# Token attention on packed score rows, with its setup chain and its pairs in a new order

**Trace summary.** How to read it: one execution, slowest core, us unless ns; L and a number is a source line. 1 busy time by engine, 2 the same in 40 slices (tenths; PEclk the granted TensorE clock), 3 DMA queues, 4 the chain that set the end, 5 groups by cost and what they waited for, 6 DMA issues and landing times.

```text
span 527.9 us, 10316 instructions
## 1 busy us (share of the span) xinstructions
PE 397.3 (75%) x4151; PEld 272.7 (52%) x4152; DVE 276.3 (52%) x834; ACT 150.6 (29%) x316; POOL 98.1 (19%) x106
## 2 busy tenths in 40 slices
PE   9756779787767856989999999998934489888000
PEld 5634556564445543773677777776333322677000
DVE  1354492937446659955666666565355430376112
ACT  2215353525312113112445444444000000343000
POOL 2302020201023324203000000000110574000474
PEclk9667785989979976557999999999775679999555
DMA  8560000000090000006500000000100001232111
GB/s 305 223 248 18 3 2 2 4 5 19 15 219 2 1 1 0 16 15 255 255 5 1 4 6 5 5 6 5 34 0 0 19 25 37 71 99 71 35 40 35
DMA packets 19736, 27.84 MB, mean 53 GB/s; under 512 B 12680, under 2 KB 17416, under 8 KB 19048
## 3 DMA queue, kind: packets, MB, share of 16 engines
q1 hardware_dynamic: 16144, 23.86, 13.4%
q0 software_dynamic: 1536, 1.58, 1.3%
q10 hardware_dynamic: 2016, 1.84, 1.0%
HBM read 21.50 MB, written 6.03 MB: 52 GB/s over the span
## 4 chain that ended last, share of the span: by engine, by line
PE 56%; DVE 20%; issue 9%; POOL 6%; ACT 5%; DMA 2%; DVEq 1%; POOLq 0%; SPq 0%
PE bank L1230 47%; PE bank L1233 9%; POOL windows L510 4%; DVE q_sum L786 3%; POOL rstd L444 2%; DVE windows L1201 1%; DVE ln_parts L854 1%; DVE xT L871 1%; DVEq L1198 1%; ACT xT L724 1%; DVE ln_mv L860 1%; DVE sc_sb L809 1%; DVE sc_sb L813 1%; DVE head_buf L793 1%; DVE mx_sb L812 1%
## 5 line engine op out<-in xcount | busy, mean ns | idle before, releaser
L1230 PE MATMUL bank<-windows 65*64 65x64 f32 (+3 forms) x976 | 94.8, 266 | 2.7 <-DVE windows L1201 2.2
L1230 PEld LDWEIGHTS bank<-windows 65*64 65x64 f32 (+3 forms) x976 | 66.0, 153 | 4.9 <-ACT windows L720 3.5
L1230 PE MATMUL bank<-zero 128*64 128x512 f32 x104 | 53.6, 674 | 4.1 <-DVE hL L1186 2.3
L1098 DVE TENSOR_REDUCE xT<-bank 96x2 f32<-96x384 f32 (+1 forms) x48 | 26.5, 552 | 44.3 <-PE bank L1230 44.3
L689 ACT ACTIVATE head_buf<-head_buf 96x384 f32<-96x384 f32 x48 | 25.1, 523 | 64.4 <-DVE head_buf L1101 64.4
L444 POOL TENSOR_TENSOR rstd<-ln_v,mhalf 128x6 f32<-128x6 f32 x16 | 24.6, 1536 | 89.1 <-DVE ln_v L862 89.1
L1233 PE MATMUL bank<-w_tok,xT 128*128 128x128 f32 (+2 forms) x104 | 18.7, 318 | 24.0 <-DVE xT L871 12.8
L1230 PEld LDWEIGHTS bank<-zero 128*64 128x64 f32 x104 | 15.6, 156 | 38.5 <-issue 34.9
L1230 PE MATMUL bank<-xT 64*64 64x64 f32 (+2 forms) x192 | 32.8, 314 | 1.8 <-ACT xT L609 0.8
L510 POOL DMA_INDIRECT windows<-y_slots,addr x24 | 22.7, 946 | 57.2 <-DMA y_slots<-windows 50.2
L1233 PE MATMUL bank<-w_tok,windows 128*128 128x128 f32 (+1 forms) x184 | 29.2, 302 | 3.6 <-ACT xT L537 3.1
(11 more groups left out here) (208 smaller groups left out, 637.4 us busy)
## 6 DMA issues: line engine op xcount, KB each, us to landing
big<-in_x SPq DMA_DIRECT2D x4, 2048.0 KB, 13.0
big<-in_w_experts SPq DMA_DIRECT2D x1, 6144.0 KB, 18.2
x_slots<-zero SPq DMA_DIRECT2D x1, 1792.0 KB, 12.5
windows<-x_slots SPq DMA_DIRECT2D x14, 128.0 KB, 2.1
y_slots<-windows ACTq DMA_DIRECT2D x14, 128.0 KB, 1.7
w_ssm<-in_w_ssm SPq DMA_DIRECT2D x1, 448.0 KB, 8.4
hL<-tokens_in SPq DMA_DIRECT2D x2, 192.0 KB, 2.4
tokens_in<-hL SPq DMA_DIRECT2D x2, 192.0 KB, 1.8
```

The lines of the kernel that those rows point to most:

```text
L1098: link(red(S_max[:, n % 3, 0:heads], scores, AX.X, ALU.max))
L1230: return nc.tensor.matmul(out, lhsT, rhs, start=start, stop=stop, **kw)
```

**Starting point.**

| what | us |
|---|---|
| median of three runs (lowest, highest) | 530.08 (530.01, 533.28) |
| the profiled execution, its own time | 529.7 |
| span of its profile | 527.9 |
| TensorE matmuls busy | 397.3 (75%) |
| VectorE busy | 276.3 (52%) |
| ScalarE busy | 150.6 (29%) |
| GpSimd busy | 98.1 (19%) |
| mean granted TensorE clock | 0.821 of full speed |

**Reference program.**

```python
q = x.reshape(b, d, gw, GS, gh, GS).mean(axis=(3, 5))
qp = (q @ Wq.T + bq).reshape(b * n, 1, NH, dh).transpose(0, 2, 1, 3)
kp = (kv @ Wk.T + bk).reshape(b * n, L, NH, dh).transpose(0, 2, 1, 3)
vp = (kv @ Wv.T + bv).reshape(b * n, L, NH, dh).transpose(0, 2, 1, 3)
scores = jnp.einsum('bhqd,bhkd->bhqk', qp, kp) / jnp.sqrt(jnp.float32(dh))
ctx = jnp.einsum('bhqk,bhkd->bhqd', jax.nn.softmax(scores, axis=-1), vp)
out = q + ctx.transpose(0, 2, 1, 3).reshape(b * n, 1, d) @ Wo.T + bo
```

**Change tried.** First, the scores of two windows share 32 rows: the head queries are stored with 16 zero columns between the two windows of a pair of windows, so that a 32-column slice holds one window's queries in its first half or the other's in its second, and two matmuls accumulate both windows into one block. The softmax arrays become 128 x 512, one PSUM bank in place of two (pairs alternate between two banks), with four turns of probabilities in place of eight and 32 one-column bias matmuls in place of 128. To match, the query means are stored in another order and `add_queries` takes two instructions.

Second, the power chain moves to PSUM bank 7 and the lag chain to bank 3, and both are interleaved with the first pair's sums (`sums`), turns and queries.

Third, the order of the pairs changes on three engines. TensorE turns and scores pair p + 1 around the work of pair p and projects the values of pair p - 1 at the start of the next turn of the loop; the scan matrices of a layer come at the end of a turn. VectorE centres and normalises a pair without the means between. The fourth pair stands outside the loops of TensorE and ScalarE.

Layout, softmax and scores (small changes in GpSimd's waits, in the bank of a copy and in added waits are left out):

```diff
-        HEADS = 16 * WIN + 16
-        head_buf = sb("head_buf", [128, 2 * HEADS + 512 + 1024])
+        HEADS = 16 * WIN
+        PADDED = 24 * WIN
+        head_buf = sb("head_buf", [128, HEADS + PADDED + 512 + 1024])
         q_head = head_buf[:, 0:16 * WIN].rearrange("p (n j) -> p n j", j=16)
-        qk_sb = head_buf[:, HEADS:2 * HEADS]
-        qb_sb = sb("qb_sb", [128, 16])
-        sc_sb = sb("sc_sb", [128, 16, KWIN])
-        mx_sb = sb("mx_sb", [128, 16])
-        sm_sb = sb("sm_sb", [128, 16])
+        qk_sb = head_buf[:, HEADS:HEADS + PADDED]
+        qk_pairs = qk_sb.rearrange("p (u z h) -> p u z h", z=3, h=16)
+        qb_sb = sb("qb_sb", [128, 8])
+        sc_sb = sb("sc_sb", [128, 8, KWIN])
+        mx_sb = sb("mx_sb", [128, 8])
+        sm_sb = sb("sm_sb", [128, 8])
...
+            pool.memset(qk_pairs[:, :, 1, :], 0.0).then_inc(s["consts_set"], 1)
...
-                copy(qk_sb[:, 0:512], bank[4][:, :])
-                copy(qk_sb[:, 512:1024], bank[5][:, :]).then_inc(s["qk_ready"], 1)
+                for k in range(2):
+                    ins = copy(qk_pairs[:, 16 * k:16 * k + 16, 0:3:2, :],
+                               bank[4 + k][:, :].rearrange("p (u w h) -> p u w h", w=2, h=16))
+                ins.then_inc(s["qk_ready"], 1)
...
-                copy(qb_sb[:, :], bank[6][:, 64:80]).then_inc(s["qb_ready"], 1)
+                copy(qb_sb[:, :], bank[6][:, 64:72]).then_inc(s["qb_ready"], 1)
             def center(p):
                 if p:
                     dve.wait_ge(s["pT_ps"], p)
-                for k in range(2):
-                    ins = tt(sc_sb[:, 8 * k:8 * k + 8, :], bank[2 + k][:, :].rearrange("p (g k) -> p g k", k=64),
-                             qb_sb[:, 8 * k:8 * k + 8].unsqueeze(2).broadcast_to([128, 8, 64]), ALU.add)
-                link(ins)
+                link(tt(sc_sb[:, :, :], bank[2 + p % 2][:, :].rearrange("p (g k) -> p g k", k=64),
+                        qb_sb[:, :].unsqueeze(2).broadcast_to([128, 8, 64]), ALU.add))
                 link(red(mx_sb[:, :], sc_sb[:, :, :], AX.X, ALU.max))
-                tt(sc_sb[:, :, :], sc_sb[:, :, :], mx_sb[:, :].unsqueeze(2).broadcast_to([128, 16, 64]), ALU.subtract)\
+                tt(sc_sb[:, :, :], sc_sb[:, :, :], mx_sb[:, :].unsqueeze(2).broadcast_to([128, 8, 64]), ALU.subtract)\
                     .then_inc(s["centered"], 1)
             def normalise(p):
                 dve.wait_ge(s["exped"], p + 1)
...
             def spread_probabilities(p):
...
-                        ins = copy(pT_sb[64 * w:64 * w + 64, 16 * k:16 * k + 16, w, :],
-                                   bank[2 + k][64 * w:64 * w + 64, :].rearrange("p (c j) -> p c j", j=32)[:, :, 0:16])
+                    ins = copy(pT_sb[64 * w:64 * w + 64, :, w, :],
+                               bank[2 + p % 2][64 * w:64 * w + 64, :].rearrange("p (c j) -> p c j", j=16))
...
             def keyed_queries(p):
...
+                for t in range(4):
+                    for a in range(2):
+                        for j in range(4):
+                            u = 2 * (4 * t + j) + a
+                            mm(bank[6][32 * j:32 * j + 32, 64 + 2 * t + a:65 + 2 * t + a], head_buf[:, 32 * u:32 * u + 32], wt("tok_bk"))
...
-                mm(bank[5][:, :], wt("tok_Wk"), head_buf[:, 512:1024])
-                pe.wait_ge(s["consts_set"], 2)
-                for n, j, slot in slots():
-                    ins = mm(bank[6][32 * j:32 * j + 32, 64 + slot:65 + slot], head_buf[:, 16 * n:16 * n + 32], wt("tok_bk"))
-                ins.then_inc(s["qk_ps"], 1)
+                mm(bank[5][:, :], wt("tok_Wk"), head_buf[:, 512:1024]).then_inc(s["qk_ps"], 1)
             def scores(p):
...
-                if p:
...
-                    pe.wait_ge(s["pT_ready"], p)
-                for n, j, slot in slots():
-                    ins = mm(bank[2 + slot // 8][32 * j:32 * j + 32, 64 * (slot % 8):64 * (slot % 8) + 64],
-                             qk_sb[:, 16 * n:16 * n + 32], xw[p % 2][:, n, :])
+                pe.wait_ge(s["consts_set"], 1)
+                if p == 1:
+                    pe.wait_ge(s["rx_ready"], 6)
+                if p >= 2:
...
+                    pe.wait_ge(s["pT_ready"], p - 1)
+                for t in range(4):
+                    for a in range(2):
+                        for w in range(2):
+                            for j in range(4):
+                                c = 4 * t + j
+                                at, slot = 48 * (2 * c + a) + 16 * w, 2 * t + a
+                                ins = mm(bank[2 + p % 2][32 * j:32 * j + 32, 64 * slot:64 * slot + 64], qk_sb[:, at:at + 32],
+                                         xw[p % 2][:, 4 * c + 2 * w + a, :], start=w == 0, stop=w == 1, skip_group_check=True)
...
             def turn_probabilities(p):
...
-                for t in range(8):
-                    ins = transpose(bank[2 + t // 4][:, 128 * (t % 4):128 * (t % 4) + 128],
+                for t in range(4):
+                    ins = transpose(bank[2 + p % 2][:, 128 * t:128 * t + 128],
```

VectorE's order, with the functions that it calls (`extended` and `lags` are the two loops of the setup chain as functions):

```diff
+            def sums(p, rows):
+                dve.wait_ge(xs[p], 16)
+                for gw in rows:
...
+            def means(p, rows=range(8)):
+                link(sums(p, rows))
+                ts(q_mean[:, p, :].rearrange("p (g a w) -> p g w a", a=2, w=2),
+                   q_sum[:, :].rearrange("p (g w a) -> p g w a", a=2, w=2), 1.0 / KWIN, None, ALU.mult).then_inc(s["q_ready"], 1)
...
-            means(0)
+            extended(0)
+            extended(1)
+            sums(0, range(2))
+            extended(2)
+            dve.wait_ge(s["z_ready"], 4)
+            copy(r_lag[:, :, 0:L], Z[:, :, :, D]).then_inc(s["rx_ready"], 1)
+            dve.wait_ge(s["pow_ready"], 3)
+            copy(A6[:, :, :], pw[:, AT[6], :, 0, :]).then_inc(s["a6_ready"], 1)
+            sums(0, range(2, 4))
+            lags(0)
+            sums(0, range(4, 6))
+            lags(1)
+            means(0, range(6, 8))
+            lags(2)
             head_queries(0)
+            lags(3)
+            sums(1, range(4))
             key_bias(0)
-            means(1)
-            center(0)
-            normalise(0)
+            lags(4)
+            means(1, range(4, 8))
             for p in range(PAIRS):
+                center(p)
                 if p + 1 < PAIRS:
                     head_queries(p + 1)
+                normalise(p)
+                if p:
+                    values(p - 1)
                 spread_probabilities(p)
                 if p + 1 < PAIRS:
                     key_bias(p + 1)
                 if p:
                     add_queries(p - 1)
-                if p + 1 < PAIRS:
-                    center(p + 1)
-                    if p + 2 < PAIRS:
-                        means(p + 2)
-                    normalise(p + 1)
-                else:
-
-                    dve.wait_ge(hf["tok_in"][0], 16)
-                    norm_a(0, half(hL, 0))
-                    norm_b(0)
-                    norm_c(0, half(hL, 0))
-                    norm_d(0, 0, y1, "u_ready")
-                    add_bin(0)
-                values(p)
+                if p + 2 < PAIRS:
+                    means(p + 2)
+
+            dve.wait_ge(hf["tok_in"][0], 16)
+            norm_a(0, half(hL, 0))
+            norm_b(0)
+            norm_c(0, half(hL, 0))
+            norm_d(0, 0, y1, "u_ready")
+            add_bin(0)
+            values(PAIRS - 1)
             states(0, 0)
```

TensorE's order (`level(n)` is a step of the powers, `extend_lags(n)` of the lags):

```diff
-            for n in range(3, 7):
-                level(n)
-                extend_lags(n - 3)
-            pe.wait_ge(s["pow_ready"], 7)
-            extend_lags(4)
+            level(3)
...
-            pe.wait_ge(s["pow_ready"], 7)
+            level(4)
             pe.wait_ge(s["z_ready"], 4)
+            x_blocks(0, range(2))
+            extend_lags(0)
+            level(5)
+            x_blocks(0, range(2, 4))
+            extend_lags(1)
+            level(6)
             project_queries(0)
+            x_blocks(0, range(4, 6))
+            extend_lags(2)
             keyed_queries(0)
-            x_blocks(0, range(8))
+            x_blocks(0, range(6, 8))
+            extend_lags(3)
             scores(0)
-            scan_matrices(0)
-
-            for p in range(PAIRS):
-                if p + 1 < PAIRS:
-                    project_queries(p + 1)
+            extend_lags(4)
+            project_queries(1)
+            for p in range(PAIRS - 1):
+                if p:
+                    project_values(p - 1)
+                x_blocks(p + 1, range(2))
+                keyed_queries(p + 1)
                 turn_probabilities(p)
-                if p + 1 < PAIRS:
-                    keyed_queries(p + 1)
-                    x_blocks(p + 1, range(4))
+                x_blocks(p + 1, range(2, 4))
                 if p:
                     project_out(p - 1)
-                if p + 1 < PAIRS:
-                    scores(p + 1)
+                scores(p + 1)
                 if p:
```

(145 more changed lines are left out.)

6 lines of the change are left out of this document (3 added, 3 removed).

**After the run.** Change in run time: -4.6%.

| | before, us | after, us |
|---|---|---|
| median of ten runs (lowest, highest) | 531.27 (527.53, 534.61) | 512.46 (504.19, 513.56) |
| span of the profiled execution | 527.9 | 511.5 |
| its mean granted TensorE clock | 0.821 | 0.817 |

By the medians of all ten runs the change takes off 18.8 us, a ratio of 512.46 / 531.27 = 0.965. The executions of the changed kernel form two groups, two of ten at 504 to 506 us and eight at 512 to 514 us, and the ratio by the fast executions, 0.954 (95% interval 0.948 to 0.961), leaves out most of the second group.

A forecast was written before the change was run, and what follows sets the result against it. The chain of waits up to the tokens' layer norm at 128.9 us was taken to bound the kernel, with TensorE nearly the limit in the pairs. Setup 11 plus pairs 6, less about 2 for the clock: 514 us, range 505 to 522.

The forecast's parts named there:

- The pairs: From the first centring to the layer norm of the tokens: 81.4 us falls to about 75, 6 us won.
- the shorter wait counts only down to TensorE's own work: In the pairs: TensorE, busy 22.2 of 26 us, is nearly the limit; its work falls some 1.5 us a pair.
- the first two periods: The two pair periods between 47.5 and 92.0 us in the kernel before, taken as 22.3 us each.
- the one-column bias matmuls: TensorE's bias matmuls in the pairs: fall from 5.7 us to about 1.4 over four pairs.
- The setup: Up to the first centring: interleaved sums and most turns fall into gaps of the power chain, 11 us won.
- the first centring put at 36 us: End of the setup: first centring moves from 47.5 to 36 us, with lag steps and second pair's sums before it.
- The clock: About 2 us off the gain for TensorE working more densely at a granted clock already at 0.76.
- The other side: Engines wait at their queue heads: each period grows 5 us, setup gains nothing, 537 us; slower by over 1% 0.03.

**Why the prediction held, and what was wrong in it.**

**The outcome and its cause.** 514 us was forecast and 512.5 us measured. The main cause of the gain is in the four pairs of the token attention, where TensorE waits less for VectorE's softmax: its idle time before the turns of the probabilities fell from 9.5 to 2.7 us, and its idle time in all four pairs from 18.4 to 10.0 us. With the packed score rows and the new order of the pairs, and the setup left in series as it was, the kernel took 514.5 us against 529.5 us, that is 15.1 us less. The packed rows alone gave 11.3 us (518.3 us), the new order alone 6.5 us (523.1 us). Together they give 2.7 us less than the sum of the two, which fits that both shorten the same wait, though the ranges of the runs are as wide.

**The pairs: mis-sized, 6 us forecast, 13.7 us measured.** The mechanism was right: half-sized passes (1.22 us became 0.69 us) and the sums of the window means moved out of the softmax. The size failed at the step that the shorter wait counts only down to TensorE's own work, with TensorE nearly the limit already. That was read from one stretch of 26 us, in which TensorE was busy for 22.2 us (85%); over the four pairs it was busy for 62.9 of 81.3 us (77%). The 6 us priced only the work that TensorE is spared, and there the forecast was near: its busy time fell by 5.2 us. The idle time of TensorE was left out of the sum, and it fell by 8.4 us. The single changes show the same: packing alone took 9.2 us off the 81.3 us, 4.3 of them busy and 4.9 idle, and the new order alone 6.6 us, 3.6 of them busy. The forecast also set the first two periods at 22.3 us each; that is their mean, and they took 18.6 and 25.9 us.

The busy time of 22.2 us was moreover no fixed amount of work, for it was read at a mean granted clock of 0.76. The period of the second pair, with packed rows, new order and serial setup, took 17.0 us with TensorE busy for 14.6 us in an execution in which the clock stayed at 1.00; in the changed kernel it took 21.2 us with TensorE busy for 19.3 us at 0.76. This does not explain the 13.7 us, since the mean clock of the four pairs was 0.81 before and 0.83 after.

A smaller slip went the other way: the one-column bias matmuls were forecast to fall from 5.7 to 1.4 us and fell to 3.8 us. The profile has two records for each, so their number is halved, from 512 records to 256, and not quartered; and most of them met the low clock: 64 records took 1.03 us at a granted clock of 0.50 and 0.71 us at 1.00, where the 128 records before took 1.89 and 1.24 us.

**The setup: mis-sized, 11 us forecast, 1.8 us measured in the profiled execution.** The failed step is the first centring put at 36 us; it came at 45.7 us. Two things made it late. The first is TensorE's time for the chain with the turns woven into it: TensorE was busy for 32.6 of the 38.3 us before the centring, and the granted clock fell from 1.00 to 0.50 at about 10.5 us, so that a step of the power chain took 1.91 us and not 1.09 us, and the turns woven between the steps delayed them in turn. In another execution of the same kernel the clock held until after 24 us, and the scores of the first pair were done at 35.0 us instead of 41.8 us. The second is VectorE's order. In both executions the first centring began 3.9 us after the last score, because VectorE was busy with the window sums of the second pair and a lag copy, which it had begun 1.6 us before that score was done. With the setup in series it began 0.1 us after the last score, as VectorE formed these sums while TensorE was still busy. The forecast said that the sums stand before the first centring, and named VectorE's sums as a danger, but gave them no price. An order with the first centring ahead of them was not tried, so what it would give in all is open.

With the clock held the first centring came at 38.9 us, 9 us earlier than the 47.9 us of the serial setup (whose clock had fallen at about 17 us), and that execution had a span of 505.3 us in place of 511.5 us. So the forecast fits one kind of execution and not the usual one, in which interleaving is worth 2.2 us (47.9 to 45.7 us). It was worth 2.5 us where both setups were slow from the first matmul (50.1 to 47.6 us), that is, without the five dummy matmuls that TensorE makes while it waits for its first weights. The totals, 514.5 us in series and 509.5 us interleaved, with ranges that overlap (512.1 to 516.1 and 504.1 to 516.7 us), do not fix its size more closely.

**The clock.** The forecast took 2 us off its gain for a lower clock. That was right in kind but put in the wrong stretch: the pairs ran at a mean granted clock of 0.83, not lower than the 0.81 of before, and the setup at 0.63 where it had been 0.74. The two executions of the changed kernel issue the same instructions up to the point where one loses the clock and the other doesn't, so the order of the program does not settle when it falls. In the one it fell at about 10.5 us in the midst of work (TensorE busy for all of the 2 us around it), in the other at 25.4 us, when TensorE had just run out of work. What chooses between them stays open. Without the dummy matmuls the power steps took 1.97 us from the first on, TensorE ran at half speed for 30 us of nearly continuous work (busy for 27.8 of the 30 us from 9 us on), and the first centring moved from 45.7 to 47.6 us.

The Trainium skill ("TensorE: Matmul & The Clock Gate", Part 1) says that "the default state is throttled, and activity releases the throttle", and that how much of its start a kernel spends at the low clock varies from run to run. The slow first matmuls without the dummy ones agree with the first half of the quoted sentence; the second half is not borne out by the 30 us of work that followed at half speed. The 6.8 us between the two executions of the changed kernel are a variation from run to run too, though of a fall and not of the start. The same page calls the trace's records of the clock unreliable and advises a cross-check; the run without the dummy matmuls agrees, with a granted clock written as 1.00 over half-speed durations.

**The other side.** The forecast named as a danger that an engine would be held up by the order of its own queue, VectorE's sums and ScalarE's exponentials among them. Both came true in part. The sums are the 3.9 us above. In the last pair of the changed kernel VectorE waits 8.4 us for the exponential behind the copies of the scan matrices, while TensorE works for 5.7 us of that time. The stretch after the last centring grew from 12.4 to 16.7 us, and to 19.8 us with the new order alone. Of these last 7.4 us, 5.1 are busy time of TensorE, in part work moved there from the middle stretches, which were 13.3 us shorter, and 2.3 are idle time; how much of it is due to the late exponential was not tested.

**Right by luck.** The mechanisms were right in the main, but the total is right because an overestimate of the setup (9 us) and an underestimate of the pairs (8 us) cancel. What follows the layer norm hardly changed (399.1 and 398.2 us).

**To carry to other kernels.**

Before TensorE's busy time is taken as a floor, read its busy share over the whole of what the change touches and not in its densest stretch, price the idle time that goes beside the work that goes, and read the granted clock of the same stretch: a period with 19 us of busy TensorE at 0.76 had 15 us of it at full speed. When work is woven into the gaps of a serial chain on TensorE, price the chain and the filling at the slow clock too, and look at what the other engines' orders now put ahead of the first result: here sums that had run beside TensorE came to stand in front of the softmax. Halving the arrays of a softmax in the loop's wait was worth more here than reordering around it (11.3 and 6.5 us).

**What the runs showed of the hardware.**

The granted clock of the profile can read 1.00 while TensorE runs at half speed: without dummy matmuls at the start, sixteen records of 64 x 64 matmuls took 1.91 to 1.97 us and eight records of 128 x 128 turns 1.92 to 1.97 us for 30 us on end at a written clock of 1.00, as long as at a written 0.50 (1.91 to 1.97 us) and nearly twice as long as at full speed (1.09 us). The durations of a repeated instruction are the safer reading.

The same kernel, with the same instructions, lost its clock at about 10.5 us in one execution and at 25.4 us in another. That made 6.8 us of its setup, and the spans are 6.2 us apart.
